# One plain float32 matmul per chunk for the experts' features and logits, in place of two float32r matmuls on split parts

### Which function is being tuned?

```python
def cond(x, language_ids, W, Wr, A, B):              # E = 8 experts, rank R = 16
    base = jnp.einsum('btd,od->bto', x, W)
    logits = jnp.einsum('btd,ed->bte', x, Wr) + 5.0 * one_hot(language_ids)[:, None]
    topw, topi = jax.lax.top_k(logits, 2)
    weights = jax.nn.softmax(topw, axis=-1)
    gates = jnp.sum(jax.nn.one_hot(topi, E) * weights[..., None], axis=-2)
    h = jnp.einsum('btd,erd->bter', x, A)
    return base + 2.0 * jnp.einsum('bter,bte,eor->bto', h, gates, B)

def ffn(y, lora_A, lora_B, W, bias, lora_weights):
    h = jnp.einsum('bsd,nrd->nbsr', y, lora_A)
    lora = jnp.einsum('nbsr,nor->bso', h, lora_B * (2.0 * lora_weights)[:, None, None])
    return jnp.einsum('bsd,od->bso', y, W) + bias + lora
```

### What does the change do?

Each step of `h_steps` becomes one plain float32 matmul of the raw x chunk with 136 raw columns of A and Wr. The splitting of A21, A and Wr, the sum of the two halves and its buffers go; VectorE reads the logits and features from PSUM. S1 to S4 get buffers of their own, so that raw x stays whole until the steps have read it, and the loads of x wait for that. A and Wr are loaded into `aw` directly, after the sixteenth block of the first stage.

```diff
-        aw = at("aw", 112, [P, KD, 2 * HR], f32r)
+        aw = at("aw", 112, [P, KD, HR])
...
-        s_raw = {"S1": x_raw["A21"], "S2": x_raw["A11"], "S3": s3_raw, "S4": x_raw["A12"]}
+        s_raw = {k: at(f"raw_{k}", kb, [P, HALF]) for k, kb in (("S1", 176), ("S2", 178), ("S3", 124.5), ("S4", 116.5))}
...
             sp.wait_ge(m_product, 16)
             sp.dma_start(bias_row[:, :], bias.partition_broadcast(P)).then_inc(bias_loaded, 16)
+            sp.dma_start(aw[:, :, 0:ER], a.rearrange("p (c n) -> p c n", c=KD)).then_inc(aw_loaded, 16)
+            sp.dma_start(aw[:, :, ER:HR], wr).then_inc(aw_loaded, 16)
...
                 if q + 2 < PAIRS and q + 2 > 0:
-                    sp.wait_ge(x_lo_done["A22"], q + 2)
-                    sp.wait_ge(s_summed["S1"], q + 2)
-                    load_x("A22", q + 2)
-                    sp.wait_ge(x_lo_done["S2"], q + 2)
+
+                    sp.wait_ge(x_lo_done["A11"], q + 2)
+                    sp.wait_ge(s_summed["S3"], q + 2)
+                    sp.wait_ge(s_summed["S2"], q + 2)
+                    sp.wait_ge(h_product[0], q + 2)
+                    load_x("A11", q + 2)
+                    sp.wait_ge(x_lo_done["A12"], q + 2)
                     sp.wait_ge(s_summed["S4"], q + 2)
-                    load_x("A11", q + 2)
+                    load_x("A12", q + 2)
...
-            def part_of_h(s, q):
-                if q >= 1:
-
-                    act.wait_ge(hl_ready[s], q)
-                act.wait_ge(h_product[s], q + 1)
-                nc.scalar.activation(h_part[:, s, :], ps[:, H_BANK[s], HR:2 * HR], ACT.Copy).then_inc(h_part_read[s], 1)
...
-            def sum_of_h(s, q):
-                dve.wait_ge(h_part_read[s], q + 1)
-                if q >= 1:
-
-                    dve.wait_ge(gh_ready, q)
-                nc.vector.tensor_tensor(hl[:, s, :], ps[:, H_BANK[s], 0:HR], h_part[:, s, :], add)\
-                  .then_inc(hl_ready[s], 1)
...
             def h_steps(q):
 
                 for s in range(SUBS):
-                    dst = ps[:, H_BANK[s], 0:2 * HR]
+                    dst = ps[:, H_BANK[s], 0:HR]
                     for c in range(KD):
                         kind = f"A{s + 1}{c // KH + 1}"
-                        x, k = op_of(kind, q), c % KH
+                        k = c % KH
                         if c == 0 and q >= 1:
 
                             if s == 0:
-                                pe.wait_ge(hl_ready[0], q)
+                                pe.wait_ge(gh_ready, q)
                             else:
                                 pe.wait_ge(g_lo_done, q)
                         if k == 0:
-                            pe.wait_ge(x_lo_done[kind], q + 1)
-                        nc.tensor.matmul(dst, x[:, 0, k, :], aw[:, c, :], start=(c == 0), stop=False)
-                        ins = nc.tensor.matmul(dst[:, HR:2 * HR], x[:, 1, k, :], aw[:, c, 0:HR],
-                                               start=False, stop=(c == KD - 1))
+                            pe.wait_ge(x_loaded[kind], 16 * (q + 1))
+                        ins = nc.tensor.matmul(dst, x_raw[kind][:, k * P:(k + 1) * P], aw[:, c, :],
+                                               start=(c == 0), stop=(c == KD - 1))
                         if c == KD - 1:
                             ins.then_inc(h_product[s], 1)
                         yield
```

More of the change, by code:

```diff
@@ L37 @@
 PIECES = [("F00", 0), ("W0", 1), ("F01", 2), ("F02", 3), ("F03", 0), ("W1", 1), ("W2", 2),
-          ("F10", 3), ("F11", 0), ("F12", 1), ("F13", 2), ("A", 3),
+          ("F10", 3), ("F11", 0), ("F12", 1), ("F13", 2),
           ("W3", 0), ("W4", 1), ("W5", 0), ("W6", 1), ("W7", 0), ("W8", 1)]
@@ L88 @@
 A_KINDS = ("A11", "A12", "A21", "A22")
+SPLIT_KINDS = ("A11", "A12", "A22")
 S_KINDS = ("S1", "S2", "S3", "S4")
@@ L115, in adaln_ffn @@
         ident = sb("ident", [P, P])
-        wr_raw = sb("wr_raw", [P, KD, E])
-        h_part = sb("h_part", [P, SUBS, HR])
-        hl = sb("hl", [P, SUBS, HR])
         gh = sb("gh", [P, 3, ER])
@@ L154, in adaln_ffn @@
         f_lo = [at(f"f{h}_lo", 112 + 32 * h, [P, KD, HALF], f32r) for h in range(NH)]
-        aw = at("aw", 112, [P, KD, 2 * HR], f32r)
+        aw = at("aw", 112, [P, KD, HR])
         bias_row = at("bias_row", 120.5, [P, D])
-        s3_raw = at("s3_raw", 124.5, [P, HALF])
         g_hi = at("g_hi", 126.5, [P, 3 * P], f32r)
@@ L163, in adaln_ffn @@
         w_lo = [at(f"w{j}_lo", 164 + 8 * j, [P, KD, P], f32r) for j in range(3)]
-        X_AT = {"A22b": 160, "S2": 164, "A11": 168, "A12": 172, "A21": 176, "A22a": 180,
+        X_AT = {"A22b": 160, "S2": 164, "A11": 168, "A12": 172, "A22a": 180,
                 "S1": 144, "S3": 148, "S4": 152}
@@ L194, in adaln_ffn @@
         bf_loaded = [sem(f"bf_loaded{h}") for h in range(NH)]
-        coef_loaded, wr_loaded = sem("coef_loaded"), sem("wr_loaded")
+        coef_loaded, aw_loaded = sem("coef_loaded"), sem("aw_loaded")
         ids_loaded, bias_loaded = sem("ids_loaded"), sem("bias_loaded")
@@ L204, in adaln_ffn @@
         w_hi_done, w_lo_done, w_front_lo = sem("w_hi_done"), sem("w_lo_done"), sem("w_front_lo")
-        aw_hi_done, aw_lo_done = sem("aw_hi_done"), sem("aw_lo_done")
         m_product, m_act_read, m_dve_read = sem("m_product"), sem("m_act_read"), sem("m_dve_read")
@@ L211, in adaln_ffn @@
                                                                         "lang_ready"))
-        x_hi_done = {k: sem(f"x_hi_{k}") for k in A_KINDS + S_KINDS}
-        x_lo_done = {k: sem(f"x_lo_{k}") for k in A_KINDS + S_KINDS}
+        x_hi_done = {k: sem(f"x_hi_{k}") for k in SPLIT_KINDS + S_KINDS}
+        x_lo_done = {k: sem(f"x_lo_{k}") for k in SPLIT_KINDS + S_KINDS}
         s_summed = {k: sem(f"summed_{k}") for k in S_KINDS}
@@ L217, in adaln_ffn @@
         h_product = [sem(f"h_product{s}") for s in range(SUBS)]
-        h_part_read = [sem(f"h_part_read{s}") for s in range(SUBS)]
-        hl_ready = [sem(f"hl_ready{s}") for s in range(SUBS)]
         bias_ready, b_set, c_set = sem("bias_ready"), sem("b_set"), sem("c_set")
@@ L237, in _ @@
         def _(sp):
-            dram = {"A": a} | {f"W{n}": w_blocks[d] for n, d in enumerate(W_ROWS)}
+            dram = {f"W{n}": w_blocks[d] for n, d in enumerate(W_ROWS)}
             dram |= {f"F{h}{q}": ffn_w[h, q] for h in range(NH) for q in range(KD // 2)}
@@ L251, in _ @@
                      "F11": [(ft0_even_lo, 4), (ft0_odd_lo, 4)], "F12": [(w_lo_done, 2), (w_front_lo, 2)],
-                     "F13": [(w_lo_done, 3)], "A": [(ft1_lo, 2)], "W3": [(ft1_lo, 4)], "W4": [(ft1_lo, 6)],
+                     "F13": [(w_lo_done, 3)], "W3": [(ft1_lo, 4)], "W4": [(ft1_lo, 6)],
                      "W5": [(w_lo_done, 4)], "W6": [(w_lo_done, 5)], "W7": [(w_lo_done, 6)], "W8": [(w_lo_done, 7)]}
@@ L260, in _ @@
                     load_low_rank(1)
-                if name == "A":
-                    sp.dma_start(wr_raw[:, :, :], wr).then_inc(wr_loaded, 16)
+                if name == "F13":
                     for b in range(P // SEQ):
@@ L294, in _ @@
                 if 0 <= q < PAIRS - 1:
-                    sp.wait_ge(x_lo_done["S4"], q + 1)
-                    load_x("A12", q + 1)
                     if q >= 1:
@@ L302, in _ @@
                 if q + 2 < PAIRS and q + 2 > 0:
-                    sp.wait_ge(x_lo_done["A22"], q + 2)
-                    sp.wait_ge(s_summed["S1"], q + 2)
-                    load_x("A22", q + 2)
-                    sp.wait_ge(x_lo_done["S2"], q + 2)
+                    sp.wait_ge(x_lo_done["A11"], q + 2)
[4 more added lines that the diff above has]
+                    sp.wait_ge(x_lo_done["A12"], q + 2)
                     sp.wait_ge(s_summed["S4"], q + 2)
-                    load_x("A11", q + 2)
+                    load_x("A12", q + 2)
                 if q >= 0:
                     store(q, 22, q + 1)
+                    store(q, 11, q + 1)
                 if q + 2 < PAIRS and q + 2 > 0:
-                    sp.wait_ge(x_lo_done["S1"], q + 2)
+                    sp.wait_ge(s_summed["S1"], q + 2)
+                    sp.wait_ge(h_product[1], q + 2)
                     load_x("A21", q + 2)
+                    sp.wait_ge(x_lo_done["A22"], q + 2)
+                    load_x("A22", q + 2)
                 if q >= 0:
-                    store(q, 11, q + 1)
                     store(q, 21, q + 1)
@@ L383, in hi_x @@
                     act.wait_ge(s_summed[kind], q + 1)
-                user = next(k for k in PRODUCTS + ("h",) if LEFT.get(k, "A21") == kind)
+                user = next(k for k in PRODUCTS if LEFT[k] == kind)
                 back = 2 if kind == "A22" else 1
                 if q >= back:
[L388 to L391, removed]
+                    act.wait_ge(product_done[user], q - back + 1)
                 nc.scalar.activation(op_of(kind, q)[:, 0, :, :].rearrange("p c n -> p (c n)"),
```

(56 more changed lines are left out.)

### Where does the old version spend its time?

The page is one execution under the profiler, slowest core; times in us unless marked ns, Lnnn a source line. Parts: engine busy times, 40 slices in busy tenths (PEclk is TensorE's granted clock), DMA queues, the critical chain, the costliest instruction groups (busy, mean ns, idle before and its releaser), DMA issues.

```text
span 329.2 us, 4242 instructions
## 1 busy us (share of the span) xinstructions
PE 323.3 (98%) x1550; PEld 270.5 (82%) x1550; DVE 196.7 (60%) x444; ACT 101.4 (31%) x186; POOL 40.3 (12%) x29
## 2 busy tenths in 40 slices
PE   7999999999999999999999999999999999999996
PEld 6778888888888888888888888888888888888884
DVE  2955166354630589969728846945954963972731
ACT  3667152323331544334205113303311321421000
POOL 0778341112211300000000000000000000000000
PEclk9999999999999999999999999999999999999999
DMA  7776211021011136155235235243342332402002
GB/s 203 295 252 211 66 66 64 0 64 67 10 54 66 64 127 178 79 191 194 64 127 192 65 109 167 81 126 117 127 141 87 139 112 103 170 14 83 32 35 93
DMA packets 15291, 36.48 MB, mean 111 GB/s; under 512 B 2088, under 2 KB 2088, under 8 KB 15272
## 3 DMA queue, kind: packets, MB, share of 16 engines
q1 hardware_dynamic: 15272, 36.22, 32.9%
HBM read 27.83 MB, written 8.39 MB: 110 GB/s over the span
## 4 chain that ended last, share of the span: by engine, by line
PE 93%; DVE 2%; DMA 1%; ACT 1%; issue 1%; POOL 0%; SPq 0%; DVEq 0%
PE ps L995 48%; PE ps L941 10%; PE ps L939 10%; PE ps L936 9%; PE ps L981 5%; PE ps L982 3%; PE ps L1006 3%; PE ps L1007 2%; PE ps L1008 2%; DMA coef<-in_lora_weights 1%; DVE raw L576 1%; PE ps L1015 1%; ACT f_hi L336 1%; DVE f_lo L581 1%; PE ps L914 0%
## 5 line engine op out<-in xcount | busy, mean ns | idle before, releaser
L995 PE MATMUL ps<-diff,x_S 128*128 128x512 f32 x288 | 76.7, 400 | 0.0
L820 DVE TENSOR_TENSOR x_nat<-ps,x_nat 128x512 f32<-128x512 f32 x56 | 38.5, 690 | 58.4 <-PE ps L1008 49.4
L995 PEld LDWEIGHTS ps<-diff,x_S 128*128 128x128 f32 x288 | 50.7, 189 | 8.3 <-DVE x_nat L820 0.2
L939 PE MATMUL ps<-f_lo,w_hi 128*128 128x512 f32 x144 | 56.2, 391 | 0.3 <-POOL f_lo L526 0.3
L936 PE MATMUL ps<-f_hi,w_lo 128*128 128x512 f32 x144 | 56.1, 390 | 0.1
L995 PE MATMUL ps<-direct,x_A 128*128 128x512 f32 x192 | 44.8, 389 | 0.0
L995 PEld LDWEIGHTS ps<-direct,x_A 128*128 128x128 f32 x192 | 36.0, 188 | 7.5
L941 PE MATMUL ps<-f_hi,w_hi 128*128 128x512 f32 x144 | 35.6, 389 | 0.0
L939 PEld LDWEIGHTS ps<-f_lo,w_hi 128*128 128x128 f32 x144 | 27.0, 188 | 6.6 <-POOL f_lo L526 0.7
L936 PEld LDWEIGHTS ps<-f_hi,w_lo 128*128 128x128 f32 x144 | 27.0, 188 | 6.0 <-ACT f_hi L336 0.5
L941 PEld LDWEIGHTS ps<-f_hi,w_hi 128*128 128x128 f32 x144 | 27.0, 188 | 5.6
(11 more groups left out here) (102 smaller groups left out, 429.7 us busy)
## 6 DMA issues: line engine op xcount, KB each, us to landing
raw_A<-in_xt SPq DMA_DIRECT2D x32, 256.0 KB, 2.7
x_nat<-in_xn SPq DMA_DIRECT2D x16, 512.0 KB, 4.3
out_t<-x_nat SPq DMA_DIRECT2D x32, 256.0 KB, 2.1
raw<-in_w_blocks SPq DMA_DIRECT2D x9, 512.0 KB, 3.3
raw<-in_ffn_w SPq DMA_DIRECT2D x8, 512.0 KB, 4.5
lora<-in_lora_a SPq DMA_DIRECT2D x2, 256.0 KB, 4.1
lora<-in_lora_b SPq DMA_DIRECT2D x2, 256.0 KB, 4.3
raw<-in_a SPq DMA_DIRECT2D x1, 512.0 KB, 3.6
```

Of the source, the lines that this page charges most:

```text
L820: nc.vector.tensor_tensor(quarter, ps[:, 3 * (q % 2) + bank, :], quarter, add).then_inc(done, 1)
L939: nc.tensor.matmul(dst, hi[:, c, :], f_lo[h][:, c, :], start=False, stop=False)
L995: ins = nc.tensor.matmul(dst, x[:, i, c, :], right(RIGHT[name], c, j), start=(first and n == 0), stop=(n == 3 * KH - 1), skip_group_check= ...
```

### How fast was the old version?

| what | before |
|---|---|
| time, median of 3 runs | 331.44 us (331.34 to 331.45) |
| the profiled execution, time / span | 331.38 us / 329.2 us |
| PE busy | 323.3 us (98%) |
| PEld, weight loads, busy | 270.5 us (82%) |
| DVE busy | 196.7 us (60%) |
| ACT busy | 101.4 us (31%) |
| POOL busy | 40.3 us (12%) |
| PE share of the chain that ended last | 93% |

### What did the forecast say?

TensorE, busy for 98% of the span, was taken to bound the kernel where the change acts. The changed price of 128 steps, expected at about -0.5 us, gave 330.9 us, with a range of 329.5 to 332.6 us.

### Faster or slower?

The edit hardly moved the run time (-0.23%).

The kernel after takes 330.75 us (median of 21 runs, 330.35 to 331.28), the kernel before beside it 331.58 us (21 runs, 331.27 to 332.18). The ratio is 0.9977, with a 95% interval of 0.9971 to 0.9983: faster by 0.23%, 0.76 us of 331.58. The profiled execution of after took 330.82 us, at a span of 329.0 us.

What follows compares the result with a forecast made beforehand.

Steps and rivals of the forecast that it cites:

- The step's price: Steps on TensorE: one plain float32 matmul costs 0.235 to 0.25 us, against 0.24 before, the same within a few per cent.
- The step that failed: Second stage: TensorE waits for nobody, so work VectorE and ScalarE lose (A21's split, two additions per pair) is off path.
- The sum: Over 128 steps, between -1.9 and +0.6 us; about -0.5 us expected, as consecutive steps at the start gain least.
- The slower side: Float32 records keep the warm-up's mean distance, 0.19 us: step 0.38 us, time about 349 us; held unlikely; chance of slower 0.22.

### Why the time came out as forecast, and which step failed

The forecast was 330.9 us, and 330.75 us were measured. The price of the step was read nearly rightly, but most of the gain came from elsewhere: 0.25 us from what the change does to VectorE and ScalarE, which the forecast had called off the path, and 0.37 us from outside the span. That the time fell so near the forecast is luck.

A step, here, is the product of one chunk of 128 of the inner dimension with A and Wr. The main cause that the runs settle is VectorE's path from the last step to the choice of experts in the first pair. Before, ScalarE copied one half of each sum out of PSUM and VectorE added it before the choice could begin; an addition that frees a bank for TensorE stood behind that choice, and a weight load of TensorE waited for it. With this copy and sum alone put back into the changed kernel, the second stage went from 207.99 to 208.38 us (208.40 in the original), one weight load waited 0.4 us on that addition, and the time was 331.03 us. The split of A21, the larger part of the work saved on VectorE, cost the second stage nothing: put back alone, it left it at 208.00 us. Which of the two, copy or sum, costs the more is not shown.

This wait is not all that the original lost in its first pair, which took 30.06 us, against 29.67 in the changed kernel and 29.95 with copy and sum put back. The original's step is a little dearer (0.236 against 0.232 us where steps follow one another), and another weight load came about 0.1 us late, on VectorE's addition of the pair's first product. No run put that second wait back alone, and it stayed away with the copy, the sum and the split all put back, so which part of the change removed it is open.

The other part of the gain is no part of the span: 2.15 us lay between time and span in the original, 1.78 us after. With copy, sum and split all back, the gap was 2.05 us and the time 331.25 us, level with the original (ratio 0.9997, 0.9988 to 1.0005). What makes this gap is open.

Point by point:

- The step's price. It was said that a plain float32 matmul of 136 columns, two records, would cost as much as the two float32r matmuls within a few per cent. It does: where steps follow one another, one took 0.236 us before and 0.232 after, the latter a little below the forecast range of 0.235 to 0.25; in a later pair the period of a step and three matmuls was 0.92 and 0.93 us. The original with only its step replaced took 331.42 us beside 331.43. The Trainium skill, "FP8 and Floating Point Precision", section "TensorE Precision Notes", states that a true float32 product takes four passes through the array; the trace agrees as far as it goes, with 0.232 us for 136 columns (four times 136 is 544) beside 0.227 us for 512 columns of float32r; the passes themselves are in no row.
- The step that failed: "in the second stage it waits for nobody. So the work that VectorE and ScalarE lose ... is off the path". That was read from the waits of TensorE's matmuls. The waits of its weight loads, which the forecast left out, had a row of 0.2 us on VectorE's addition, in the second stage. The ends of matmuls are modelled, and they cover a pause of that size. The Trainium skill, "Perfetto Trace Analysis", section "Tensor Engine Instruction (MATMUL, LD_WEIGHTS)", says that a matmul's end is estimated and not observed; the trace agrees: matmuls of 512 columns stand at 0.4 us each while their starts are 0.227 us apart, and where the weight load waited no wait stands on the matmul rows.
- The sum. About -0.5 us was expected, all of it from steps. The bounds given for it, -1.9 and +0.6 us, do not follow from the prices beside them: 128 steps at 0.235 to 0.25 us instead of 0.24 make -0.6 to +1.3 us. Measured were -0.76 us: the new step by itself shortened the second stage by 0.16 us, the rest of the change by 0.25 us more, and the gap outside the span shrank by 0.37 us. The forecast time held because gains that it left out took the place of one that it over-rated.
- The slower side. Had the float32 records kept the mean distance of the warm-up matmuls at the kernel's start, 0.19 us, the time would have been about 349 us. They ran at 3.71 / 32 = 0.116 us, near the 0.11 us between the last warm-up records.

### What carries over to other kernels?

Read the waits of the weight loads as well as those of the matmuls before calling TensorE unhindered: a wait of 0.2 us stood only there. When work on another engine goes, look not at how much it is but at what stands behind it in that engine's order: a copy and an addition of 0.3 us each in a dependent chain cost time that the split of A21, with more work, did not. When a trial brings the time back, compare it pair by pair and wait by wait with the original, as equal sums can be made of different parts. And compare time less span between two kernels, for a difference there is in no row of the trace.

### What did the runs show that I had not expected?

The time of a run exceeds its span by an amount that is steady for one program (within about 0.07 us either way) and differs between programs: 2.14 to 2.17 us for the original and for it with the new step, 2.05 us for the changed kernel with all side work back, 1.77 to 1.81 us for the changed kernel and for six variants of it. Eight unused semaphores, eight used ones, 72 instructions more on VectorE, 48 more on ScalarE, and either half of the side work each left it at the low value; both halves together did not. What sets it was not found.

A plain float32 matmul of 136 columns held TensorE for 0.232 us, about as long as a float32r pair of 272 and 136 columns, 0.236 us. Splitting both operands by hand bought no time on TensorE at this width.
